# Two blocks of value products, moved together behind a key tile's fourth score product

### What is the reference?

```python
x = x + 0.5 * ffn(layernorm(x), ...)
q, k, v = (split(lora_linear(layernorm(x), W, b, Bm, Am)) for each of q, k, v)   # (2, 16, 1024, 16)
scores = einsum('bhqd,bhkd->bhqk', q, k) * HEAD_DIM ** -0.5
attn = softmax(scores, axis=-1)
out = einsum('bhqk,bhkd->bhqd', attn, v)
x = x + lora_linear(out, Wo, bo, Bo, Ao)
x = x + 0.5 * ffn(layernorm(x), ...)
```

### What does the change do?

Both blocks of the previous tile's value products are issued behind the tile's fourth score product; before, the first one stood behind the second score product. No product is added or dropped, and no semaphore changes its count.

```diff
                     score(g, 4 * kt)
                     ahead(g, 2 * kt)
                     score(g, 4 * kt + 1)
-                    if g or kt:
-                        mix(*divmod(g * KEY_TILES + kt - 1, KEY_TILES), 0)
                     score(g, 4 * kt + 2)
                     ahead(g, 2 * kt + 1)
                     score(g, 4 * kt + 3)
                     if g or kt:
+                        mix(*divmod(g * KEY_TILES + kt - 1, KEY_TILES), 0)
                         mix(*divmod(g * KEY_TILES + kt - 1, KEY_TILES), 1)
```

### Where does the old version spend its time?

How to read it: one execution, slowest core, us unless ns; L and a number is a source line. 1 busy time by engine, 2 the same in 40 slices (tenths; PEclk the granted TensorE clock), 3 DMA queues, 4 the chain that set the end, 5 groups by cost and what they waited for, 6 DMA issues and landing times.

```text
span 885.5 us, 14318 instructions
## 1 busy us (share of the span) xinstructions
PE 836.4 (94%) x5424; PEld 528.5 (60%) x5424; DVE 674.1 (76%) x1093; ACT 489.2 (55%) x941; POOL 173.5 (20%) x185
## 2 busy tenths in 40 slices
PE   4899999999999999999999999999768999999996
PEld 4687888887865333333333333333356878888885
DVE  5888788786698699999999999594044887585854
ACT  3444333333433588888888888599734433232322
POOL 2441202021020033333333222122410012020100
PEclk9899999999999699999999999699979999999999
DMA  7010000000132222223333222101000000000000
GB/s 261 25 49 1 0 1 1 1 1 1 34 51 37 38 40 43 43 41 65 63 65 63 39 43 38 48 26 39 1 1 1 1 0 25 1 6 20 1 24 24
DMA packets 19300, 27.86 MB, mean 31 GB/s; under 512 B 4576, under 2 KB 13600, under 8 KB 19232
## 3 DMA queue, kind: packets, MB, share of 16 engines
q1 hardware_dynamic: 19040, 26.56, 13.4%
q10 hardware_dynamic: 192, 0.39, 0.2%
HBM read 12.09 MB, written 2.10 MB: 16 GB/s over the span
## 4 chain that ended last, share of the span: by engine, by line
PE 83%; ACT 4%; DVE 4%; issue 3%; SPq 3%; DMA 2%; POOL 1%; ACTq 0%; DVEq 0%
PE front_ps L1463 14%; PE front_ps L1446 12%; PE max_ps L1406 6%; PE ffn_gate_ps L48 5%; PE ffn_gate_ps L50 5%; PE ffn_out_ps L631 5%; PE ffn_gate_ps L49 5%; PE ffn_out_ps L633 5%; PE ffn_out_ps L632 5%; PE ffn_up_ps L50 3%; PE ffn_up_ps L48 3%; PE ffn_up_ps L49 3%; SPq L1197 3%; ACT probs L1549 2%; PE ffn_up_ps L374 2%
## 5 line engine op out<-in xcount | busy, mean ns | idle before, releaser
L1617 DVE TENSOR_REDUCE maxima<-max_ps 128x2 f32<-128x1024 f32 x256 | 311.5, 1223 | 37.7 <-PE max_ps L1406 35.1
L1549 ACT ACTIVATE probs<-front_ps 128x512 f32<-128x512 f32 x512 | 276.2, 597 | 46.7 <-PE front_ps L1446 38.5
L746 ACT ACTIVATE ffn_tanh<-ffn_gate_ps 128x512 f32<-128x512 f32 x96 | 57.4, 598 | 219.2 <-PE ffn_gate_ps L50 219.2
L1463 PE MATMUL front_ps<-probs,values 128*32 128x256 f32 x2048 | 171.3, 408 | 4.9 <-ACT mixed_t L1554 4.5
L978 DVE SCALAR_TENSOR_TENSOR ffn_gated<-ffn_tanh,ffn_gate_ps 128x512 f32<-128x512 f32 x96 | 65.7, 685 | 76.2 <-ACT ffn_tanh L746 76.2
L1446 PE MATMUL front_ps<-q_stack,k_stack 49*128 49x512 f32 x256 | 103.6, 482 | 2.5 <-ACT probs L1549 1.7
L1463 PEld LDWEIGHTS front_ps<-probs,values 128*32 128x32 f32 x2048 | 41.6, 110 | 100.1 <-issue 58.0
L1368 POOL TENSOR_TENSOR inverse_sum<-turned,minus_one 128x16 f32<-128x16 f32 x16 | 46.6, 2914 | 268.3 <-ACT turned L1561 268.3
L1406 PE MATMUL max_ps<-ffn_xlo,ffn_xhi 48*128 48x512 f32 x256 | 98.1, 465 | 0.0
L1446 PE MATMUL front_ps<-ffn_xhi,ffn_xlo 49*128 49x512 f32 x256 | 92.6, 457 | 0.8 <-ACT probs L1549 0.8
L1406 PE MATMUL max_ps<-k_stack,q_stack 48*128 48x512 f32 x256 | 91.5, 469 | 0.2
(11 more groups left out here) (181 smaller groups left out, 1300.8 us busy)
## 6 DMA issues: line engine op xcount, KB each, us to landing
q_stack<-block SPq DMA_DIRECT2D x48, 64.0 KB, 2.3
ffn_xhi<-block SPq DMA_DIRECT2D x48, 64.0 KB, 2.3
ffn_xlo<-block SPq DMA_DIRECT2D x48, 64.0 KB, 2.3
k_stack<-block SPq DMA_DIRECT2D x42, 64.0 KB, 2.3
x_sb<-in_x SPq DMA_DIRECT2D x4, 512.0 KB, 7.4
out<-x_sb SPq DMA_DIRECT2D x4, 512.0 KB, 2.9
ffn_out_rows<-in_down SPq DMA_DIRECT2D x4, 256.0 KB, 4.7
weights_again<-in_gate SPq DMA_DIRECT2D x2, 512.0 KB, 3.7
```

The costliest lines, as they stand in the source:

```text
L1463: mm = pe.matmul(mixed_ps[strip:strip + STRIP, at:at + HALF // 2], values[g % SLOTS][:, kt, j, :], probs[:, (g * KEY_TILES + kt) % PROBS, ...
L1549: act.activation(probs[:, tile % PROBS, j, half * HALF:(half + 1) * HALF], score_ps[:, n % RING, :], ACT.Exp, scale=SCORE_SCALE).then_inc( ...
L1617: v.reduce_max(maxima[:, g % 2, m // 2, m % 2, :], max_ps[:, m % 2, :, :], axis=AXIS_X).then_inc(pair_max, 1)
```

### What were the times without the change?

| | before |
|---|---|
| time, median of 2 runs | 887.63 us (882.31 to 892.94) |
| the profiled execution: its own time, its span | 887.26 us, 885.5 us |
| PE busy | 836.4 us (94%) |
| DVE busy | 674.1 us (76%) |
| ACT busy | 489.2 us (55%) |
| exponentials, line 1549 | 512, mean 597 ns |
| reductions of maxima, line 1617 | 256, mean 1223 ns |
| value products, line 1463 | 2048 instructions, 171.3 us busy |

### What did the forecast say?

TensorE, VectorE and ScalarE were taken as almost level, with the chain of waits through TensorE alone. Fewer changes saved 13 us over 128 tiles, capped by VectorE to 4 us: 888 - 4 = 884 us, range 870 to 902 us.

### Faster or slower?

The edit cost 2.6% of the run time.

The changed kernel took 902.67 us (median of 11 runs, 893.47 to 907.21). The kernel before took 884.59 us over all of its 10 runs (870.88 to 914.36). The ratio of these medians is 1.020; over the fast runs alone, those within 1.5% of the fastest of the same kernel, the ratio is 1.0263, with a 95% interval of 1.0201 to 1.0326, so the change made the kernel slower by 2.6%.

What follows compares the result with a forecast made beforehand.

Steps and rivals of the forecast that it cites:

- fewer changes between scores and value products: TensorE switching between scores and value products twice a tile instead of four times: 0.05 us saved each, 0.1 us a tile.
- What bounds the kernel: Attention tiles: chain of waits through TensorE alone, 2.46 us; VectorE 2.47 us; ScalarE's exponentials 2.27 us, waiting only 0.22 us.
- The cut, by a quarter of VectorE's idle time: VectorE caps the 13 us saving: of 18 us idle in 300 us of attention, perhaps a quarter recovered, 4 us.
- The strongest way to the other side: Three-buffer score ring: fourth score awaits first exponential; loop 2.54 us, 10 us in all, 898 us; slower over 2%: 0.14.
- The turns of the groups: Where attention passes between groups: the ring loop would cost more than its 10 us there, no size given.
- The idle weight load of 0.41 us: TensorE's weight load idle 0.41 us at a change of work; 0.05 us taken as saved per change that goes.

### Why was the prediction wrong?

The prediction was 884 us, within 870 to 902 us, slightly faster; the kernel took 902.67 us and is 2.6% slower. Its sum held one term, a small saving from having fewer changes between scores and value products.

- **The main cause.** Scores pass through a ring of three banks, so a tile's fourth score needs the exponential of the first. With both value blocks behind it, the tile became a loop: first score 0.44, exponential 0.61, fourth score 0.49, sixteen value products 1.00 us and 0.12 us of handovers, together 2.66 us; measured from tile to tile it is 2.67 us against 2.46 us before. A group of eight tiles went from 20.96 to 22.20 us, 19.8 us for sixteen groups. Two runs show the cause. With exponentials of 384 instead of 512 columns, 0.11 us shorter, the tile was 0.11 us shorter and the kernel took 885.33 us. With the maxima taken over half of the keys, which left the group at 22.21 us, a fourth bank in the ring took it to 20.68 us. The order of before with the same lighter maxima took 19.53 us; of the 1.15 us between them the trace shows a wait for a reduction, which was not tested by itself.

- **What bounds the kernel: right as far as it went.** TensorE and VectorE were level before, and the operations kept their lengths. But I took the chain of waits, which went through TensorE alone, to mean that ScalarE left room, and looked only at the 0.22 us per tile that it sat idle. What counts is how much work stands between a buffer's release and its next fill, and the old order kept 0.57 us of value products there instead of 1.00.

- **The step that failed: the sum took 0.1 us a tile as saved by fewer changes between scores and value products, and put the fourth score's wait for an exponential at nothing.** The saving itself came, and a little larger: sixteen value products in one piece take 1.00 us where two pieces took 1.14, 0.07 us for each of the two changes that went. But the scores' part grew from 4 x 0.33 = 1.32 to 1.67 us, since the fourth score waited and had lost the maximum product that ran beside it. The net is 0.35 - 0.14 = +0.21 us a tile, where I forecast -0.1 and cut it to -4 us in all. The cut, by a quarter of VectorE's idle time, went by an attention of 300 us, and its value products run from 284 to 636 us in the trace before; but VectorE didn't win idle time back either, it had 35.2 us of it from 320 to 560 us instead of 14.7.

- **The strongest way to the other side was the right mechanism, undersized.** As a rival I gave this very loop 0.6 us of exponential, 0.3 for each of the two scores, 1.14 of value products and 0.2 of handovers, 2.54 us a tile and 898 us, and it measured 2.67 us. Its value products were shorter than I put them (1.00 against 1.14) and its handovers too (0.12 against 0.2), but the fourth score took 0.49 instead of 0.3 us up to the first value product and the first score 0.44 instead of 0.3 us up to its exponential. Whoever waits for a single score waits for its whole length. The 0.3 us stood in no row, and the chain of waits before had shown 0.43 us for one score. The turns of the groups, which I expected to add more, cost less than before (0.84 instead of 1.28 us a group). Even 2.54 us exceeded 2.46 us by my own reckoning, so it should have been the forecast and the saving the rival.

- **The idle weight load of 0.41 us was no wait for ScalarE.** The prediction derived its saving from this row: the trace names an exponential as the releaser of a first score's weight load, with 0.41 us idle before it, and I took part of it as a cost of the change of work. After the change the same 0.41 us stands before a first score (435.68 us) whose bank had been emptied about 1 us earlier, and the products ran on without a gap. So this row prices neither a wait for ScalarE nor a change of work. The wait that cost something shows in the start of the fourth score, 0.44 us behind the last maximum product's start, where neighbouring products ahead of it start 0.24 us apart.

- **Not the cause.** With maximum products and reductions over half of the keys the group stayed at 22.21 us, so neither VectorE nor TensorE's load made the loss. Nor did the place: with both blocks behind the second score a plain tile took the same 2.67 us (907.62 us in all). Nor did the clock: executions of the two kernels with the same mean clock differ by 17 to 20 us.

The Trainium skill, page "TensorE: Matmul & The Clock Gate", section "The mechanism" of Part 3, says that products keep their program order, while weight loads can be pulled ahead of them. The trace agrees: the last exponential that the sixteen value products needed ended at 435.67 us, and they started at 437.36, behind the fourth score of 436.93.

### What carries over to other kernels?

With a ring of n buffers, write down for every place the work that stands in order between the fill that waits for a release and the next fill; the release, that work and the consumer's one operation make a loop, and it must stay shorter than the tile, however idle the consumer looks on average. Here the independent work of an in-order engine was better spread between the fills: bunching it saved 0.14 us a tile and cost 0.35 us. Before a product is moved, look which product runs beside it: with the fourth score between two value blocks, that score took 0.42 us by itself, where neighbours in a run of scores and maximum products start 0.24 us apart.

### What did the runs show of the hardware?

The granted clock of TensorE differed between these kernels in ways that I can't explain by their order of work. With the fourth score between the two value blocks it stood at the lower level, 1.2 GHz, for most of the attention. Stretches of that kernel (columns: busy us and count of PE, PEld, DVE, ACT, POOL, granted clock, DMA share, GB/s):

```profile
275.00:280.00 5.00, 5.00 (x32) 3.44 (x30) 4.84 (x5) 1.34 (x3) 0.00 (x0) 1.00 0.17 30
280.00:285.00 5.00, 4.31 (x23) 2.53 (x21) 3.79 (x5) 3.36 (x7) 0.00 (x0) 0.90 0.63 103
285.00:290.00 5.00, 5.00 (x27) 1.99 (x26) 2.48 (x3) 2.26 (x5) 0.00 (x0) 0.50 0.47 79
```

```profile
400.00:760.00 360.00, 360.00 (x1809) 141.70 (x1801) 173.63 (x155) 176.33 (x325) 53.50 (x42) 0.50 0.15 28
760.00:780.00 20.00, 20.00 (x171) 8.77 (x169) 16.11 (x15) 16.61 (x32) 6.92 (x6) 0.95 0.17 53
780.00:815.00 35.00, 34.97 (x304) 15.22 (x300) 29.05 (x27) 30.19 (x58) 12.36 (x10) 1.00 0.06 17
```

The clock fell in a stretch in which TensorE had been idle for 0.7 of 5 us, and then stayed at 0.50 for 360 us in which its records show no idle time at all; a group took 39.3 us there (498.13 to 537.47 us) and 22.69 us at full clock, and the kernel 1064.04 us. The kernel before had the same 4.31 us busy from 280 to 285 us and spent about 20 us at the lower clock there; the changed kernel kept 1.00 at this place. The Trainium skill, page "Advanced Engine Details and Errata", section "Clock Domains", says in a footnote that TensorE's clock is gated to 1.2 GHz when the array is idle. The fall behind an idle stretch agrees, the 360 us without an idle record don't look like it, and the measurement decides. What held the clock down was not separated, and stays open; it touches none of the comparisons at a clock of 1.00.
